# Edge messages stored in ranked rows of eight tables, then summed by one-hot matmuls, in place of scatter-adds

### What is the reference?

```python
# 6250 nodes, 48 features, 200000 edges sorted by dst; src in any order
def _L0_gnn_ref(h, edge_index, edge_attr, distances, atom_z, node_mult, batch, W1, b1, W2, b2, emb, adaptW, gamma, beta):
    src, dst = (edge_index[0], edge_index[1])
    gate = jax.nn.silu(edge_attr @ W1.T + b1) @ W2.T + b2
    ei = emb[atom_z[src]]
    ej = emb[atom_z[dst]]
    gate = gate + jnp.sum(ei * (ej @ adaptW.T), axis=-1, keepdims=True)
    cw = jnp.where(distances < CUTOFF, 0.5 * (jnp.cos(jnp.pi * distances / CUTOFF) + 1.0), 0.0)
    mj = node_mult[dst]
    msg = gate * h[dst] * (cw * mj)[:, None]
    agg = jax.ops.segment_sum(msg, src, num_segments=N)
    tot = jax.ops.segment_sum(mj, src, num_segments=N)
    agg = agg / jnp.clip(tot, 1e-08, None)[:, None]
    x = h + agg
    # then a layer norm
# reference: x = x + L0(relu(layernorm(x))); then 5 steps of a propagation over the same edges
```

### Which lines change?

The messages of a half are no longer summed by source within a tile. Each tile of the eight has a table (`msg_tab`) of 50 buckets of 640 rows of 50 numbers. The bucket is `src // 125`, and the place in the bucket is a running rank, which PE computes from one-hot rows (`rank`, `advance`) and ACT copies on (`come`). POOL stores each message with `src % 125` behind it in its place, without an addition. After the loop, 100 units of four times 128 x 5 rows are read; each is split into three bf16 parts, and PE sums it with one-hot matrices of the 125 nodes of a bucket. The rows that compared sources within a tile (`src_keys`) are no longer loaded. Type picks of a half are one multiplication and one reduction instead of eight instructions. The setup clears the eight tables, in 48 DMAs that are all issued on ACT's queue ahead of the sine and the root, and checks with 200 matmuls that no bucket overflows. The order of the work inside a half changes too: `rows`, `gates` and the messages run in three bands, and `rank` and `types` stand before `rows`. The other path of the first layer gets its own tables; it is not run with these inputs.

```diff
+MW = H + 2
+CAP = 5 * P
+TAB_ROWS = LO * CAP
...
                 def _(a):
+                    def clear(first_table, end_table):
+                        for table in msg_tab[first_table:end_table]:
+                            for c, end in zero_pieces:
+                                a.dma_start(table[0:TAB_ROWS, :].rearrange("(p r) f -> p (r f)", p=P)[:, c:end],
+                                            zeros[:, 0:end - c]).then_inc(zeroed, 16)
...
+                    clear(0, NOW)
                     a.wait_ge(angle, 1)
                     a.activation(near[:, :], wt_c[:, :], ACT.Sin, bias=half_pi[0:TE, :],
                                  scale=-PI / CUTOFF).then_inc(sined, 1)
-                    for t in msg_acc:
-                        a.dma_start(t.rearrange("(p r) f -> p (r f)", p=P), zeros[:, :]).then_inc(zeroed, 16)
                     root(a, 1)
+                    clear(NOW, HT)
...
+                    for j in range(LO):
+                        t.wait_ge(bucket_ready, j + 1)
+                        for n in range(4):
+                            m = t.matmul(ps_q[0:LO, 0:T // 4], one_column[:, LO - 1 - j:2 * LO - 1 - j],
+                                         in_bucket[:, j % 3, T // 4 * n:T // 4 * (n + 1)], start=(j == 0 and n == 0),
+                                         stop=(j == LO - 1 and n == 3))
+                        m.then_inc(bucket_mm, 1)
...
+                    link(v.tensor_copy(lo_keys, lo_c[:, :]))
+                    for j in range(LO):
+                        if j >= 3:
+                            v.wait_ge(bucket_mm, j - 2)
+                        v.tensor_scalar(in_bucket[:, j % 3, :], lo_keys, float(j), None, ALU.is_equal
+                                        ).then_inc(bucket_ready, 1)
...
-                    for i in range(1, MTAB):
-                        v.wait_ge(tabs_in[i], 16)
-                        if i >= 2:
-                            v.wait_ge(tab_read, i - 1)
-                        else:
-                            v.wait_ge(tabs_in[0], 16)
-                        v.tensor_tensor(agg_flat, tabs[:, 0, :] if i == 1 else agg_flat, tabs[:, i, :], ALU.add
-                                        ).then_inc(tab_read, 1)
...
+    TILES = CAP // P
+    UNIT = HT // 2 * TILES
+    WIDE = 14
+    UNITS = 2 * LO
+    RING = 3
...
+        for c in range(HT):
+            sp.wait_ge(scattered[c], NH * SCATTERS)
+        for u in range(UNITS):
+            if u >= RING:
+                sp.wait_ge(unit_mm, u - RING + 1)
+            j = u // 2
+            for n in range(HT // 2):
+                sp.dma_start(parts_in[:, u % RING, 0, n * TILES:(n + 1) * TILES, :].rearrange("p t f -> p (t f)"),
+                             msg_tab[u % 2 * (HT // 2) + n][j * CAP:(j + 1) * CAP, :].rearrange("(p t) f -> p (t f)", p=P)
+                             ).then_inc(unit_in[u % RING], 16)
...
-            p.wait_ge(sum_sb, h + 2)
+        def scatter(h, par):
             p.wait_ge(target_ready, h + 1)
-            for i in range(HT):
-                k, turn = i % MTAB, i // MTAB
-                if turn or not first:
-                    p.wait_ge(added[k], h * ADDS + 16 * turn)
+            for g in BANDS:
+                p.wait_ge(msg_ready, h * NBAND + g + 1)
+                p.sem_inc(passed, 1)
+                for i in range(HT)[band(g)]:
+                    p.wait_ge(scattered[i], h * SCATTERS)
                     p.sem_inc(passed, 1)
-                p.indirect_dma_start(msg_acc[k], bass.IndirectOffsetOnAxis(ap=target[:, par, i:i + 1], axis=0),
-                                     sums[:, par, i, :], None, compute_op=ALU.add).then_inc(added[k], 16)
...
-        def combine(b, par):
+            for g in BANDS:
+                if not fresh:
+                    t.wait_ge(msg_ready, (2 * b + par - 1) * NBAND + g + 1)
+                for i in range(HT)[band(g)]:
+                    for k in range(3):
+                        m = t.matmul(ps_row[:, g, GW * (i % RB):GW * (i % RB + 1)], dst_t[:, par, TE * i:TE * i + P],
+                                     window[:, par, k, :], start=(k == 0), stop=(k == 2))
+                m.then_inc(rows_mm, 1)
+
+        def rank(b, par):
+
+
             h = 2 * b + par
-            t.wait_ge(same_ready, h + 1)
-            t.wait_ge(msg_ready, h + 1)
-            t.wait_ge(sum_sb, h + 1)
-            for i in range(HT):
-                m = t.matmul(ps_sum[0:TE, (H + 1) * i:(H + 1) * (i + 1)], same[:, par, i, :], msg[:, par, i, :],
-                             start=True, stop=True)
-            m.then_inc(sum_mm, 1)
+            t.wait_ge(cum_ready, h)
+            t.wait_ge(lo_ready, h + 1)
+            out, hot = ps_rank[:, 0:HT * LO], lo_hot[:, par, :, :].rearrange("p i j -> p (i j)")
+            t.matmul(out, cap_row[:, :], stream_row[:, :, :].rearrange("o i j -> o (i j)"), start=True, stop=False)
+            t.matmul(out, one_row[:, :], cum[:, :], start=False, stop=False)
+            t.matmul(out, below[:, :], hot, start=False, stop=True).then_inc(rank_mm, 1)
+
+        def advance(b, par):
+            t.wait_ge(rank_read, 2 * b + par + 1)
+            out = ps_rank[:, 0:HT * LO]
+            t.matmul(out, one_row[:, :], cum[:, :], start=True, stop=False)
+            t.matmul(out, all_ones[:, :], lo_hot[:, par, :, :].rearrange("p i j -> p (i j)"), start=False, stop=True
+                     ).then_inc(ranked, 1)
 
         def count_group(b, par, k, soon, fresh=False):
             h = 2 * b + par
@@ -755,21 +842,24 @@
 
...
+        for u in range(UNITS):
+            j, s = u // 2, u % 2
+            t.wait_ge(nodes_hot, u + 1)
+            t.wait_ge(last_nodes_hot, u + 1)
+            t.wait_ge(low_ready, u + 1)
+            if s == 0 and j >= 2:
+                t.wait_ge(agg_read, j - 1)
+            for i in range(UNIT):
+                part = parts_in[:, u % RING, :, i, :].bitcast(BF16).rearrange("p k (f two) -> p k f two", two=2)
+                m = t.matmul(ps_row[:, j % 2, 0:3 * (H + 1)].rearrange("p (k f) -> p k f", k=3),
+                             hot_nodes[:, u % RING, :, i] if i < WIDE else hot_last[:, u % RING, i - WIDE, :], part[:, :, 0:H + 1, 1], start=(s == 0 and i == 0),
+                             stop=(s == 1 and i == UNIT - 1))
+            m.then_inc(unit_mm, 1)
...
+        def come(b, par):
+            a.wait_ge(ranked, 2 * b + par + 1)
+            a.activation(cum[:, :], ps_rank[0:1, 0:HT * LO], ACT.Copy).then_inc(cum_ready, 1)
...
+        for u in range(UNITS):
+            a.wait_ge(unit_in[u % RING], 64 * (u // RING) + 64)
+            if u >= RING:
+                a.wait_ge(nodes_hot, u - RING + 1)
+            a.activation(unit_keys[:, u % RING, :], parts_in[:, u % RING, 0, 0:WIDE, MW - 1], ACT.Copy
+                         ).then_inc(keys_sb, 1)
+            if u >= 1:
+                a.wait_ge(last_nodes_hot, u)
+            for i in range(WIDE, UNIT):
+                m = a.activation(off_node[:, i - WIDE, :], node_iota[:, :], ACT.Square,
+                                 bias=parts_in[:, u % RING, 0, i, MW - 1:MW], scale=-1.0)
+            m.then_inc(nodes_off, 1)
+            a.wait_ge(nodes_off, u + 1)
+            if u >= RING:
+                a.wait_ge(unit_mm, u - RING + 1)
+            a.activation(hot_last[:, u % RING, :, :].rearrange("p t k -> p (t k)"),
+                         off_node[:, :, :].rearrange("p t k -> p (t k)"), ACT.Relu, bias=ones[:, :], scale=-1.0
+                         ).then_inc(last_nodes_hot, 1)
...
+        def buckets(b, par, fresh=False):
+            h = 2 * b + par
+            if not fresh:
+                v.wait_ge(ranked, h - 1)
+            v.tensor_tensor(lo_hot[:, par, :, :], lo_iota[:, :, :], cols(lo_keys, h).unsqueeze(2)
+                            .to_broadcast([TE, HT, LO]), ALU.is_equal).then_inc(lo_ready, 1)
+
+        def places(b, par, fresh=False):
+            h = 2 * b + par
+            v.wait_ge(rank_mm, h + 1)
+            v.wait_ge(lo_ready, h + 1)
+            if not fresh:
+                v.wait_ge(placed, h)
+            v.tensor_tensor(rank_at[:, :, :], ps_rank[0:TE, 0:HT * LO].rearrange("p (i j) -> p i j", i=HT),
+                            lo_hot[:, par, :, :], ALU.mult).then_inc(rank_read, 1)
+            v.wait_ge(rank_read, h + 1)
+            if not fresh:
+                v.wait_ge(target_ready, h - 1)
+            v.tensor_reduce(place[:, par, :], rank_at[:, :, :], AX.X, ALU.add).then_inc(placed, 1)
+
+        def message(b, par, g):
+            v.wait_ge(gate_sb, (2 * b + par) * NBAND + g + 1)
+            n = len(range(HT)[band(g)])
+            v.tensor_tensor(msg[0:TE, par, band(g), 0:H + 1], gate[:, par, band(g), :],
+                            ps_row[0:TE, g, 0:GW * n].rearrange("p (i f) -> p i f", f=GW)[:, :, 0:H + 1], ALU.mult
+                            ).then_inc(msg_ready, 1)
+
         def half(b, par, first):
             h = 2 * b + par
```

(170 more changed lines are left out.)

234 lines of the change are left out of this document (133 added, 101 removed).

### What did one profiled run look like?

One profiled execution on the slowest core, in us unless ns is written; L12 is line 12 of the kernel. 1 busy time (PEld: TensorE's weight loads), 2 busy tenths in 40 slices (PEclk: granted clock), 3 DMA queues, 4 the chain that ended last, 5 costly groups with the idle time before them and its releaser, 6 DMA issues. The chain is left out here.

```text
span 4238.4 us, 85839 instructions
## 1 busy us (share of the span) xinstructions
PE 3030.2 (71%) x18617; PEld 2264.5 (53%) x18617; DVE 2497.0 (59%) x14193; ACT 1872.7 (44%) x4874; POOL 2607.4 (62%) x1673
## 2 busy tenths in 40 slices
PE   0117777777777777777777777776777708999999
PEld 0015555556555555565555565555555505666666
DVE  1537777777777677777777777677777653111110
ACT  0006555565655655556566656565655500000000
POOL 0708888888888888888888888888878810000000
PEclk9757777777777777867777777777777658999999
DMA  4536666665666666666666666666666517676665
GB/s 43 146 93 102 94 93 94 96 96 95 96 91 94 95 94 97 96 93 95 94 97 95 96 95 96 89 95 97 96 94 94 69 54 293 247 284 250 254 260 210
DMA packets 628355, 515.46 MB, mean 122 GB/s; under 512 B 459450, under 2 KB 617747, under 8 KB 619476
## 3 DMA queue, kind: packets, MB, share of 16 engines
q1 hardware_dynamic: 330915, 420.22, 32.1%
q0 software_dynamic: 235456, 47.11, 24.7%
q10 hardware_dynamic: 61925, 47.34, 3.5%
HBM read 417.71 MB, written 96.70 MB: 121 GB/s over the span
## 5 line engine op out<-in xcount | busy, mean ns | idle before, releaser
L665 POOL DMA_INDIRECT msg_acc<-sums,target x1600 | 2520.9, 1576 | 598.7 <-issue 437.3
L728 PE MATMUL ps_rows<-window,dst_t 128*128 128x168 bf16 x4800 | 573.8, 300 | 478.2 <-DVE msg L973 477.3
L728 PEld LDWEIGHTS ps_rows<-window,dst_t 128*128 128x128 bf16 x4800 | 522.6, 127 | 560.7 <-issue 301.0
L1595 PE MATMUL ps_prop<-chunk,y_parts 125*96 125x504 fp8e4 (+1 forms) x3000 | 622.5, 367 | 0.0
L750 PE MATMUL ps_count<-code_hot,hi_hot 128*128 128x400 bf16 x1800 | 496.1, 392 | 172.6 <-ACT slab L831 172.6
L967 DVE TENSOR_SCALAR target<-firsts,trash 125x8 int32<-125x8 f32 x200 | 51.9, 260 | 841.9 <-DMA msg_acc<-sums,target 841.9
L738 PE MATMUL ps_sum<-msg,same 125*125 125x49 f32 x3200 | 518.7, 330 | 4.8 <-issue 4.8
L738 PEld LDWEIGHTS ps_sum<-msg,same 125*125 125x125 f32 x3200 | 511.6, 252 | 5.2 <-issue 5.2
L939 DVE TENSOR_SCALAR code_hot<-code_iota,code_in 128x400 bf16<-128x400 f16 x1800 | 502.5, 333 | 0.0
L814 ACT ACTIVATE gate<-ps_gate,adapt_cw,edge_cols 125x48 f32<-125x48 f32 x1600 | 496.8, 408 | 0.0
L1595 PEld LDWEIGHTS ps_prop<-chunk,y_parts 125*96 125x96 f16 x3000 | 361.4, 123 | 237.1
(11 more groups left out here) (186 smaller groups left out, 3352.2 us busy)
## 6 DMA issues: line engine op xcount, KB each, us to landing
chunk<-counts SPq DMA_DIRECT2D x55, 3150.0 KB, 10.0
dst_keys<-dst_rows SPq DMA_DIRECT2D x200, 250.0 KB
src_keys<-src_rows SPq DMA_DIRECT2D x200, 244.1 KB
hi_keys<-hi_rows SPq DMA_DIRECT2D x200, 244.1 KB
counts<-slab ACTq DMA_DIRECT2D x200, 200.0 KB
attr<-in_edge_attr_dram SPq DMA_DIRECT2D x200, 156.2 KB
msg_acc<-sums,target POOLq DMA_INDIRECT x1600
window<-node_parts SPq DMA_DIRECT2D x200, 126.0 KB
```

Of the source, the lines that this page charges most:

```text
L665: p.indirect_dma_start(msg_acc[k], bass.IndirectOffsetOnAxis(ap=target[:, par, i:i + 1], axis=0), sums[:, par, i, :], None, compute_op=ALU ...
L728: m = t.matmul(ps_row[:, i // RB, GW * (i % RB):GW * (i % RB + 1)], dst_t[:, par, TE * i:TE * i + P], window[:, par, k, :], start=(k == 0) ...
L1595: m = t.matmul(ps[0:2 * H, n % BANKS, 0:w], y_parts[:, s % 2, j, :], source[:, :, j, :], start=(j == 0), stop=(j == LO - 1))
```

### What were the times without the change?

| | before |
|---|---|
| median of three runs | 4236.68 us (4230.67 to 4237.1) |
| the profiled execution | 4240.32 us, span 4238.4 us |
| mean granted PE clock, of 1 | 0.787 |
| PE, DVE, ACT, POOL busy | 71%, 59%, 44%, 62% of the span |
| instructions | 85,839 |
| DMA | 515.46 MB, mean 122 GB/s |

### What did the forecast say?

The prediction took POOL's scatter-adds to bound the edge loop of 200 halves, and that loop the kernel. 4237 - 680 (loop) + 385 (units) + 80 (setup) - 20 (old tables) = 4002, called 4010 us, range 3820 to 4230.

### Did it help?

The edit saved 13.8% of the run time.

The changed kernel takes 3645.29 us (median of four runs, 3639.22 to 3668.27) against 4236.89 us of the kernel before (four runs). The ratio is 0.8616, with a 95% interval of 0.8582 to 0.865: 13.8% faster. The profiled execution took 3668.27 us, the slowest of the four; its span is 3665.8 us, 572.6 us shorter than the span before.

What follows compares the result with a forecast made beforehand.

Steps and rivals of the forecast that it cites:

- POOL bounds the old loop with its eight scatter-adds a half: Edge loop before the change: the eight scatter-adds and the idle time before them take 15.4 us a half.
- POOL at 10.8 us a half in the new loop: Changed edge loop: plain stores at 1.048 us of POOL, with 0.3 us between two, take 10.8 us a half.
- DVE at about 10 us, PE at about 10 us: Changed edge loop: after work lost and gained, DVE and PE each come to about 10 us a half.
- With the waits between them I expect 12.0 us a half.: Changed edge loop: waits between POOL, DVE and PE bring a half to 12.0 us.
- The term of 680 us: Edge loop: 200 halves, each 3.4 us shorter, save 680 us.
- The units, 385 us: Reading the 51 MB of tables in 100 units: 3.8 us of DVE a unit, 385 us in all given back.
- The setup, 80 us more: Setup: clearing 51 MB and counting 50 buckets, partly under gathers and waits, costs 80 us.
- Reading and adding the four old tables, 20 us saved: The old reading and sum of four tables goes, saving 20 us by estimate.
- The slower case of the forecast, 4390 us: Longer DVE, ACT, PE chain: half 13.5 us, unit 4.5 us, setup 100 us more; about 4390 us. Slower: chance 0.11.

### Why was the prediction wrong?

The direction held and the size did not: 4010 us with a range of 3820 to 4230 us, measured 3645 us, 592 us faster and not 227. The loop's term was too small, and the reason is one step of it, named below.

- **POOL bounds the old loop with its eight scatter-adds a half.** Right, and shown. With nothing but the additions put back into the changed kernel, a half took 15.38 us, the same as before the change, and the kernel 4667 us. With nothing but the additions taken out of the old kernel, a half took 12.3 us and the kernel 3614 us, 626 us less. The main cause of the shorter time is this: an indirect transfer that adds takes 1.547 us of POOL (median), a plain one of the same 128 rows 0.96 us. The rest of the change, which makes DVE's work lighter and takes away waits for landings, brought the half from 12.3 to 10.3 us; which of the two did how much was not separated. By the Trainium skill, "Perfetto Trace Analysis", section "DMA Instruction — SWDGE (GPSIMD)", the end that the profiler reports for such an instruction is that of the making of descriptors, not of the data's movement. The trace agrees: with the additions put back the data landed 3.2 us after the issue of an instruction of 1.548 us.
- **POOL at 10.8 us a half in the new loop, from 1.048 us for a plain transfer of the setup.** Near, and 0.5 us too high: eight times 0.985 us and 0.305 us, 10.3 us.
- **DVE at about 10 us, PE at about 10 us.** DVE was busy for 759.8 / 77.6 = 9.8 us a half, PE for 8.6 us. PE ran at a granted clock of 0.94 from 1200 to 2000 us, where it had been 0.75; at a clock of 0.81, with the additions put back, the same PE work took 514.8 / 52 = 9.9 us a half.
- **"With the waits between them I expect 12.0 us a half."** This is the step that failed. I put 1.2 us of waiting on top of the 10.8 us of the busiest engine, POOL, and there is none: a half takes 10.31 us, which is POOL's eight stores with the 0.3 us that stands before each, and DVE is busy for 95% of it. Messages, rows and gates now go in three bands, and ranks and types of the next half stand ahead of its rows, so the long chain can run beside the work and not between it. In the old order, with the additions taken out, DVE did wait 1.2 us a half on top of its 11.0 us, for landings and for gates; in the new one it waits 0.45 us on top of 9.8 us. That it is the order that does it was read from the program and not tested by a run: the lighter work and the eight tables came with it. The term of 680 us measured 1017 us. Of the difference of 337 us some 240 are the waiting (200 times 1.2 us) and the rest is the store priced too high, by nearly 0.5 us a half. Of the 365 us that the forecast missed, the loop is 337, the units 36, the update 11, the setup 47 the other way, and the rest is rounding and the profiled run's distance from the median.
- **What holds 10.3 us.** Both engines, at the same height. With half of the stores left out a half stayed at 10.32 us; with a comparison of 0.93 us taken from DVE it stayed at 10.41 us; with both it fell to 9.38 us and the kernel to 3467 us. DVE's part is 9.9 us of work and one stand of 0.34 us in each half, as measured with half of the stores left out.
- **The units, 385 us: 100 pieces of the tables read, split and summed behind the loop.** The 3.8 us a unit of the forecast make 380 us. The 100 units took 349 us from the last store (2516.4 us) to the last sum (2865.4 us), 3.41 us each in their middle; DVE's two subtractions measured 1.19 us each and the comparison 1.08 us, and the loads hid under them. The terms for the instructions were near (1.1 us each), and the 0.5 us a unit put on top for the rest was too much: the collecting measured 0.30 us in every second unit, 0.15 us a unit. These add up to 3.6 us, and the overlap of DVE's records takes 0.2 us off.
- **The setup, 80 us more for clearing the tables and counting.** Too low: the first store came 126.6 us later. The 51 MB are written at 417 GB/s, which is 123 us, and no engine computes meanwhile. Ahead of the sine and the root the transfers hold up the loads of the edges, for which DVE waited 209 us where it had waited 88. The Trainium skill, "DMA: Bandwidth & Descriptors", section "Queues, rings and completion order", says that each DMA engine takes turns between the queues that have work for it, packet by packet. Loads that stand beside the clearing and take longer agree with that; no run here shows the turns themselves. With the clearing issued behind the sine and the root DVE waited 88 us for the edges again, and still only 28 us were saved (3617 us), because the clearing then stands alone at the end of the setup.
- **Reading and adding the four old tables, 20 us saved.** The stretch behind the loop, without the units, became 31 us shorter (77 us for 107.8).
- **The slower case of the forecast, 4390 us.** A half of 13.5 us and a unit of 4.5 us would have needed waits on DVE and PE that were not there; nothing of it was seen.

### What carries over to other kernels?

When an engine bounds a loop by issuing indirect transfers, price the transfer by kind from the trace: here the addition made the transfer 1.6 times as dear for POOL, and summing elsewhere paid although it read and cleared 51 MB more. Don't put waits on top of the busiest engine's work by habit; look in the new order for a wait that stands between two pieces of that engine's own work, and where there is none take the busy time with the gaps that stand before its instructions anyway. Where two engines stand at the same height, relieve both or neither: either relief alone left the loop at 10.3 to 10.4 us a half.

### What did the runs show of the hardware?

- An adding indirect transfer of 128 rows of about 200 bytes takes 1.547 or 1.548 us of POOL, a plain one 0.96 us (medians), in both kernels, and at least 0.3 us pass between two.
- The adding form also makes many more packets: the software queue moved 235,456 packets in the kernel before and 53,856 in the changed one, for 47.11 and 48.03 MB, with 24.7% and 4.6% of the DMA engines' time. With nothing but the additions put back into the changed kernel it moved 233,056 packets for the same 48.03 MB.
- The same gather of rows of 1,008 bytes took less of POOL when it named 128 rows than when it named 125: medians of 0.95 and 1.21 us. The rows are of the setup, first before, then after. In the program nothing else of this gather changed, but it runs at another time beside other transfers, and no run changed the count of rows alone:

```profile
L258 POOL DMA_INDIRECT image<-logit_tab,ntype x18: 1207/1211/1220, 184.9 to 210.7; - x18
```

```profile
L271 POOL DMA_INDIRECT image<-logit_tab,ntype x28: 942/949/3185, 296.2 to 338.8; - x28
```

- The granted clock of PE in the loop, 1200 to 2000 us, was higher in most cases where a half was shorter: 0.75 before, 0.81 with the additions put back, 0.88 in the old loop with plain stores, 0.94 after, 1.00 with both engines relieved. The length of a half is not all of it, for the first two of these have the same 15.38 us; PE was busy for 74% of the first and 64% of the second. The clock is a mean of stretches at 1.2 and at 2.4 GHz. In the changed kernel neither DVE nor POOL waited for PE in this stretch, and what the clock alone gave was not separated.
